# Attention scores as three accumulating 32-row matmuls per head, in place of one matmul over stacked operands

### What is the reference?

```
# 64 images -> 169 tokens of 128 each (8x8 patches, normalised over 10 shifted channels)
h = tok(x)
# attention, 8 heads of 16, plus 4 points of 3 coordinates per head
xn = layernorm(h)
logits = (q_s . k_s) * d**-0.5 - (qsq + ksq - 2 * q_p . k_p) * pscale
h = layernorm(h + softmax(logits) @ v_s @ wo + bo)
# 8 experts, each takes its 1024 best tokens, then scatter-add and a last layernorm
h = layernorm(h + ffn(h))
```

### What does the change do?

The spread matmuls, the stacked operands and the copies out of PSUM go. High and low parts of queries and keys stay in rings of four images, one head per 32 rows. The scores of a head are three matmuls that accumulate (high times high, high times low, low times high), each over the head's own 32 rows, which place it in one of four row groups of the array; the four heads of a group write four PSUM banks. The two ring tiles become one tile of four banks, so maxima and exponentials take two instructions of twice the size in place of four. The maxima are added to the high part of the queries, and the value copy moves from VectorE to ScalarE. The order on the queues is changed to suit.

```
-    ring = [ctx.enter_context(nc.psum_tensor(f"ring{n}", [KP, 2, 512], F32)) for n in range(2)]
+    heads4 = ctx.enter_context(nc.psum_tensor("heads4", [KP, 4, 512], F32))
...
+                for k, (st, mv) in enumerate(((0, 0), (0, 1), (1, 0))):
+                    for g in range(4):
+                        rows = slice(32 * g, 32 * g + 32)
+                        ins = mm(heads4[0:HT, g, t * TP:(t + 1) * TP],
+                                 of[st][rows, G * TP + t * HT:G * TP + (t + 1) * HT],
+                                 along[mv][rows, G * TP:(G + 1) * TP], start=(k == 0), stop=(k == 2))
+                return ins
+
+            def scores(G):
+
+                if G == 0:
+                    pe.wait_ge(s_ql, b + 1)
+                    pe.wait_ge(s_kl, b + 1)
+                    w(pe, *((s_e, 2 * a) if last else (s_m, 2 * b)))
+                else:
+                    w(pe, *((s_e, 2 * a + 1) if att else (s_m, 2 * b + 1)))
...
+            def scoresT(G):
+
+                if G == 0:
                     pe.wait_ge(s_q2, a + 1)
...
+                w(pe, *((s_m, 2 * b + G + 1) if score else (s_e, 2 * a + G)))
...
-            def to_operand(n, done, first, high, low):
-
-                for u in range(2):
-                    for k, part in enumerate((high, low)):
-                        ins = mm(ring[n % 2][:, u, 0:2 * TP], spread[:, first + k, 2 * n + u, :],
-                                 part[:].rearrange("p g c -> p (g c)"), start=(k == 0), stop=(k == 1))
-                ins.then_inc(done, 1)
...
-            if att:
-                scoresT(0)
-                scoresT(1)
+            if score:
+                scores(0)
...
+            if att:
+                scoresT(0)
+            if last:
+                pe.wait_ge(s_oT, i + 1)
+                w(pe, s_q2, min(b, NI) if isinstance(i, int) else b)
+                mm(b6[:, 0:TP], wo[:], oT[:], start=True, stop=True).then_inc(s_wo, 1)
...
+            if score:
+                scores(1)
...
             if att:
-                scoresT(3)
-            if att:
-                pe.wait_ge(s_e, 4 * a + 2)
+                pe.wait_ge(s_e, 2 * a + 1)
...
                 values(0, 0)
-            if score:
-                scores(2)
-                scores(3)
+                values(0, 1).then_inc(s_pv, 1)
             if att:
-                values(0, 1).then_inc(s_pv, 1)
+                scoresT(1)
...
                 ins.then_inc(s_mt, 1)
-            if proj:
-                spread_k(0)
-                spread_k(1)
             if att:
+                pe.wait_ge(s_e, 2 * a + 2)
+                values(1, 0)
                 values(1, 1).then_inc(s_pv, 1)
...
+            def maxima(G):
+                dve.wait_ge(s_S, 2 * b + G + 1)
+                V.tensor_reduce(mx[:, :, 4 * G:4 * G + 4].rearrange("p t g -> p g t"),
+                                heads4[0:HT, :, 0:2 * TP].rearrange("p g (t c) -> p g t c", t=2)[:, :, :, 0:TOK],
                                 AX.X, ALU.max, negate=True).then_inc(s_m, 1)
...
-                V.tensor_copy(qop[MAX_ROW:KP, i_par(r, 2)].rearrange("p g (k c) -> p (g k) c", k=2),
-                              b6[MAX_ROW:KP, 0:TP].unsqueeze(1).to_broadcast([KP - MAX_ROW, HEADS, TP])).then_inc(s_q2, 1)
+                V.tensor_tensor(qhi[:, i_ring(r, 2), :], b6[:, 0:2 * TP], qhi[:, i_ring(r, 2), :],
+                                ALU.add).then_inc(s_q2, 1)
```

More of the change, by code:

```diff
@@ L41 @@
 SETUP = 8
[L42 to L50, removed]
+FILLS = 8
+MAX_ROW = 29
+PACK = {"columns": 12, "wq": 2 * KP, "wk": 2 * KP, "wv": KP, "wo": KP, "wr": NEXP, "ident": KP, "selm": KP, "cst": 4,
         "qcst": 64, "ps8": HEADS, "zwt": ZT}
@@ L124, in tower_tokens @@
     xT = sb("xT", [KP, 2, TP])
-    spread = sb("spread", [KP, 4, 4, KP], F32R)
     qmul = sb("qmul", [KP, 2 * KP])
[L127 to L132, removed]
+    qhi = sb("qhi", [KP, UN, 2 * TP], F32R)
+    qlo = sb("qlo", [KP, UN, 2 * TP], F32R)
+    khi = sb("khi", [KP, UN, 2 * TP], F32R)
+    klo = sb("klo", [KP, UN, 2 * TP], F32R)
     ksq = sb("ksq", [KP, 2, TP])
@@ L137, in tower_tokens @@
     mhi = sb("mhi", [HT, 2, HEADS], F32R)
-    mp = sb("mp", [HT, 2, KP])
+    mp = sb("mp", [HT, 2, 2, KP])
     pT = sb("pT", [HT, 2, 4, 2, TP])
@@ L177, in tower_tokens @@
     s_ql = sem("s_q_low")
[L178 to L181, removed]
     s_k = sem("s_k_psum")
@@ L278, in _ @@
     def _(pool):
-        fills = ((gx[:, :, :, TOK:TP], 0.0), (yT[:, :, TOK:TP], 0.0), (mp[:, :, 0:MAX_ROW], 0.0), (mp[:, :, MAX_ROW:KP], 1.0), (va[:, :, :, :, DH:DH + 1], 1.0),
-                 (mhalf[:], -0.5), (mv[:], 1.0), (ones[:], 1.0 / E), (npix[:], 1.0 / NPIX),
-                 (spread[:].bitcast(F32), 0.0))
+        fills = ((gx[:, :, :, TOK:TP], 0.0), (yT[:, :, TOK:TP], 0.0), (mp[:], 0.0), (va[:, :, :, :, DH:DH + 1], 1.0),
+                 (mhalf[:], -0.5), (mv[:], 1.0), (ones[:], 1.0 / E), (npix[:], 1.0 / NPIX))
         assert len(fills) == FILLS
@@ L348, in body @@
             a, b, p, c = i + 1, i + 2, i + 3, i + 4
-            def scoresT(n):
-                G, t = n // 2, n % 2
-                if n == 0:
-                    pe.wait_ge(s_q2, a + 1)
[L358 to L367, removed]
-                ins.then_inc(s_ST, 1)
@@ L385, in to_operand, with products @@
-            def to_operand(n, done, first, high, low):
-                for u in range(2):
-                    for k, part in enumerate((high, low)):
-                        ins = mm(ring[n % 2][:, u, 0:2 * TP], spread[:, first + k, 2 * n + u, :],
-                                 part[:].rearrange("p g c -> p (g c)"), start=(k == 0), stop=(k == 1))
-                ins.then_inc(done, 1)
+            def products(of, along, G, t):
+                for k, (st, mv) in enumerate(((0, 0), (0, 1), (1, 0))):
[5 more added lines that the diff above has]
+                return ins
@@ new lines, in scores @@
+            def scores(G):
[5 more added lines that the diff above has]
+                    w(pe, *((s_e, 2 * a + 1) if att else (s_m, 2 * b + 1)))
+                at = i_ring(r, 2)
+                for t in range(2):
+                    ins = products((qhi[:, at, :], qlo[:, at, :]), (khi[:, at, :], klo[:, at, :]), G, t)
+                ins.then_inc(s_S, 1)
@@ L393, in convolution @@
+            def scoresT(G):
+                if G == 0:
+                    pe.wait_ge(s_q2, a + 1)
+                w(pe, *((s_m, 2 * b + G + 1) if score else (s_e, 2 * a + G)))
+                at = i_ring(r, 1)
+                for t in range(2):
+                    ins = products((khi[:, at, :], klo[:, at, :]), (qhi[:, at, :], qlo[:, at, :]), G, t)
+                ins.then_inc(s_ST, 1)
             def convolution(par, versions):
@@ L397, in convolution @@
                 return ins
-            def spread_q(n):
-                if n == 0:
-                    pe.wait_ge(s_ql, p + 1)
-                if score:
[L403 to L410, removed]
             def values(G, t):
@@ L439, in body @@
                 convolution(i_par(r, 4), (4,)).then_inc(s_cv, 1)
[L440 to L444, removed]
             if proj:
@@ L450, in body @@
                 ins.then_inc(s_q, 1)
-            if score:
-                scores(1)
+            if att:
[4 more added lines that the diff above has]
+                mm(b6[:, 0:TP], wo[:], oT[:], start=True, stop=True).then_inc(s_wo, 1)
             if proj:
-                w(pe, *((s_s, i + 1) if last else (s_kl, p)))
+                w(pe, *((s_s, i + 1) if last else (s_q2, b)))
+                w(pe, s_kl, p)
                 for G in range(2):
@@ L481, in body @@
                 ins.then_inc(s_sb, 1)
-            if att:
-                scoresT(2)
             if proj:
@@ L527, in body @@
                 w(pe, s_kl, p + 1 if proj else 0)
-                for t in range(2):
-                    ins = nc.tensor.transpose(b6[:, half(t)], mp[:, t, :], ident[0:HT, 0:HT])
+                for G in range(2):
+                    for t in range(2):
+                        ins = nc.tensor.transpose(b6[:, G * TP + t * HT:G * TP + (t + 1) * HT], mp[:, t, G, :],
+                                                  ident[0:HT, 0:HT])
                 ins.then_inc(s_mt, 1)
-            if proj:
-                spread_k(0)
-                spread_k(1)
             if att:
+                pe.wait_ge(s_e, 2 * a + 2)
+                values(1, 0)
                 values(1, 1).then_inc(s_pv, 1)
@@ L548, in body, with exponentials @@
             a, b, p, c = i + 1, i + 2, i + 3, i + 4
-            def exponentials(n):
-                G, t = n // 2, n % 2
-                act.wait_ge(s_ST, 4 * a + n + 1)
+            def exponentials(G):
+                act.wait_ge(s_ST, 2 * a + G + 1)
                 w(act, s_pv, 2 * a - 1 + G)
[L554 to L563, removed]
+                activation(pT[:, G].rearrange("p g t c -> p g (t c)"), heads4[0:HT, :, 0:2 * TP], ACT.Exp).then_inc(s_e, 1)
```

(73 more changed lines are left out.)

### What does the profiler show before the change?

One profiled execution on the slowest core, in us unless ns is written; L12 is line 12 of the kernel. 1 busy time (PEld: TensorE's weight loads), 2 busy tenths in 40 slices (PEclk: granted clock), 3 DMA queues, 4 the chain that ended last, 5 costly groups with the idle time before them and its releaser, 6 DMA issues. The chain is left out here.

```text
span 1445.5 us, 31766 instructions
## 1 busy us (share of the span) xinstructions
PE 1202.2 (83%) x10805; PEld 1150.5 (80%) x10805; DVE 956.2 (66%) x3126; ACT 610.6 (42%) x1217; POOL 431.0 (30%) x563
## 2 busy tenths in 40 slices
PE   5999999999999999999999999999801158777700
PEld 4999999999999999999999999999701146565500
DVE  4677777787777777777787777677447744432325
ACT  0554554554555554554555554455200023223207
POOL 3322122122213212122222213210000037777755
PEclk8999999999999999999999999999655579889955
DMA  4000000000000000000100100000070003333345
GB/s 135 1 7 27 8 26 6 27 26 8 26 5 26 21 12 27 6 26 5 28 26 5 28 5 8 7 7 7 9 239 19 0 23 68 53 54 51 50 110 220
DMA packets 55302, 52.16 MB, mean 36 GB/s; under 512 B 18783, under 2 KB 50464, under 8 KB 55000
## 3 DMA queue, kind: packets, MB, share of 16 engines
q1 hardware_dynamic: 43992, 43.17, 9.9%
q0 software_dynamic: 11264, 8.40, 4.4%
HBM read 35.58 MB, written 21.50 MB: 39 GB/s over the span
## 5 line engine op out<-in xcount | busy, mean ns | idle before, releaser
L418 PEld LDWEIGHTS bank<-va,pT 85*85 85x85 f32 (+1 forms) x4096 | 346.2, 157 | 0.4
L418 PE MATMUL bank<-va,pT 85*85 85x17 f32 (+1 forms) x4096 | 342.1, 226 | 0.0
L308 POOL TENSOR_TENSOR rs<-ve,mhalf 85x4 f32<-85x4 f32 x68 | 68.2, 1003 | 791.1 <-DVE ve L677 791.1
L698 DVE TENSOR_REDUCE smax<-ring 85x4 f32<-85x676 f32 x256 | 207.5, 850 | 36.5 <-PE ring L380 36.4
L554 ACT ACTIVATE pT<-ring 85x680 f32<-85x680 f32 x256 | 187.2, 732 | 84.9 <-PE ring L365 83.1
L560 ACT ACTIVATE qop<-ring 128x680 fp32r<-128x680 f32 x128 | 88.8, 736 | 237.5 <-PE ring L389 237.3
L779 DVE CAST qop<-bank 32x1360 fp32r<-32x1360 f32 x64 | 101.1, 1580 | 93.6 <-PE bank L529 93.6
L396 PE MATMUL bank<-gx,tokpack 128*128 128x170 f32 x640 | 142.8, 342 | 1.7 <-ACT stat L586 1.7
L380 PE MATMUL ring<-kop,qop 128*85 128x170 f32 x1024 | 131.5, 261 | 0.1
L365 PE MATMUL ring<-qop,kop 128*85 128x170 f32 x1024 | 128.1, 258 | 0.8 <-DVE qop L779 0.4
L298 POOL TENSOR_TENSOR gx<-xz,tokpack 128x169 f32<-128x169 f32 x256 | 124.5, 516 | 0.0
(11 more groups left out here) (208 smaller groups left out, 2270.3 us busy)
## 6 DMA issues: line engine op xcount, KB each, us to landing
xz<-in_xz SPq DMA_DIRECT2D x64, 182.5 KB, 2.7
acc_rows<-h_rows SPq DMA_DIRECT2D x1, 5408.0 KB, 21.0
fin<-acc_rows SPq DMA_DIRECT2D x7, 768.0 KB, 5.8
out_tokens<-fout SPq DMA_DIRECT2D x7, 768.0 KB, 3.4
w<-in_W SPq DMA_DIRECT2D x16, 256.0 KB, 3.2
h_rows<-h SPq DMA_DIRECT2D x64, 42.5 KB
h_rows<-h SPq DMA_DIRECT2D x64, 42.0 KB
tokpack<-in_tokpack SPq DMA_DIRECT2D x1, 1165.0 KB, 6.9
```

The lines of the kernel that those rows point to most:

```text
L418: ins = mm(b5[0:HT, at:at + DH + 1], pT[0:n, G, h % 4, k, half(t)], va[0:n, i_par(r, 1), k, h, :], start=(k == 0), stop=(k == 1))
L698: V.tensor_reduce(mx[:, t, 4 * G:4 * G + 4].rearrange("p (u g) -> p u g", u=2), ring[n % 2][0:HT, :, 0:2 * TP].rearrange("p u (g c) -> p u ...
```

### How fast was the old version?

| | |
|---|---|
| time, median of 3 | 1449.54 us |
| span of the profiled execution | 1445.5 us |
| PE busy | 1202.2 us (83%), 10805 matmuls |
| weight loads busy | 1150.5 us (80%) |
| VectorE busy | 956.2 us (66%) |
| ScalarE busy | 610.6 us (42%) |
| GpSimd busy | 431.0 us (30%) |

### What did the forecast say?

TensorE bounded the token stage before; afterwards a chain through VectorE and one four-bank buffer would. Its terms with two 1.1 us blocks gave 16.1 us per image, 0.7 us more over some 62 images: 1490 us, range 1395 to 1620.

### Faster or slower?

Slower: a run takes 17.5% more time than it did.

The changed kernel takes 1701.79 us (median of 4 runs, 1699.74 to 1707.35) against 1447.93 us of the kernel before on the same chip: ratio 1.1754, 95% interval 1.1733 to 1.1775. It is 254 us slower, 4.1 us for each of some 62 images.

What follows compares the result with a forecast made beforehand.

Steps and rivals of the forecast that it cites:

- every TensorE term: Token stage: score matmuls at 86 ns, spread matmuls at an estimated 172 ns, two value blocks at 1.32 us each.
- The likeliest case: Blocks of 24 score matmuls over 32 rows: row groups overlap partly, some 1.1 us per block, 1490 us in all.
- Full overlap: Score blocks: weights and products of all four row groups overlap, 0.5 us less per image, 1418 us; chance of faster 0.36.
- the forecast of slower: Whole kernel: the changed kernel takes longer than the one before, chance 0.57.
- about 12 us per image: TensorE's work in the token stage, if the four row groups run together, down from an image time of 15.43 us.
- 14.9 us (0.5 us blocks): Image time in the token stage if the four row groups run together, with two score blocks on the path.
- 16.1 us (1.1 us blocks): Image time in the token stage with partial overlap, two blocks on the path: 0.7 us more per image.
- the chain that runs through VectorE: Token stage: from normalised output through maxima, scores and value blocks to the next image, closed through one four-bank buffer.
- VectorE's term: VectorE's work per image in the token stage: 11.7 us falls to 10.2 without cast and value copy, with an add.
- the chain's sum: Image time: VectorE 10.2, value blocks and transposes 2.8, GpSimd power 1.0 less 0.5, handovers 0.4, plus two score blocks.
- the new add: VectorE's add in the token stage, a quarter of the 1.58 us cast's length, put at 0.4 us.

### Why was the prediction wrong?

**The main cause.** The change takes away the work that held TensorE's clock. In the token stage the granted clock falls from 0.98 to 0.72: TensorE, which sets the pace there, runs at half clock for, by estimate from this mean of 1.00 and 0.50, over half of the stage. Taking only the sixteen spread matmuls out of the kernel before, with four matmuls of 8 columns in their place, brought the clock to 0.78 and made that kernel slower, 1539.13 against 1449.08 us, with less to do. Putting 2.5 us of unused 128-row matmuls per image into the changed kernel, between its value blocks, brought its clock to 0.94 and made it faster, 1656.46 against 1701.79 us, with more to do; about the same time, at full clock, in matmuls of 17 columns left the clock at 0.69 (1964.95 us). The busy time of the profile does not tell the level: TensorE was busy 1015.13 of 1020 us in the run at clock 0.78 and 968.68 of 970 us in the kernel before at 0.98. By what rule the clock is granted was not shown.

**The step that failed: every TensorE term was priced at full clock.** The prediction took 86 ns per score matmul and 1.32 us per value block from a stage at 0.98 and kept them after taking 5.5 us of dense work per image (the spread matmuls and the full-row score matmuls) out of it. In the changed kernel two value blocks take 2.46 us at full clock and 4.6 us at half, and a group of four row-group matmuls 80 and 145 ns. No term of the sum, and no rival, had the clock in it.

**The overlap of the row groups was under-sized.** The likeliest case had a block of 24 row-group matmuls at 1.1 us, for partial overlap. It is 0.65 us at full clock: four matmuls take 80 ns, the time of one, and the first four 150 ns. Full overlap was the case in which the prediction saw 1418 us. So the forecast of slower was right by luck, for a reason that did not hold: the matmuls did overlap, and the kernel was slower all the same.

**TensorE, not the chain through VectorE, set the pace.** The prediction had TensorE's work fall to about 12 us per image and the image held at 14.9 us (0.5 us blocks) or 16.1 us (1.1 us blocks) by the chain that runs through VectorE and the one four-bank buffer. In the changed kernel TensorE is busy for 1164.05 of the stage's 1220 us, and its waits come to 0.9 us per image. Its work did not fall to 12 us either: with the unused 128-row matmuls put in, an image at full clock took 17.3 us, TensorE busy for 16.63 of them, and without the 2.5 us of unused matmuls that leaves 14.2 us (a busy time that may hold short waits).

How long an image of the changed kernel would be at full clock was not measured. Of the unused matmuls, those between the last two value blocks (1.23 us) are on the path; those between the first two may be hidden, since TensorE waits for VectorE behind them in some images. Without them an image is, by estimate, 14.8 to 16.1 us, against 15.43 us before, so whether the predicted 14.9 us was right for full clock stays open. Over 62 images that is 39 us saved to 42 us lost at full clock, so of the 254 us lost the clock accounts, by this estimate, for some 212 to 293 us.

VectorE's term was sized short, though little hangs on it here, and three prices in the chain's sum were misread or guessed off: a value block took 1.17 us from its start to the next work's (603.36 to 604.53 us in the kernel before), not its shown 1.32 us, the value copy 0.42 us, not 0.3, and the new add 0.51 us, not 0.4. The prediction took 1.5 us per image off its work; it fell only from 11.7 to about 11.2 us (697.19 us over 62 images). Three small operations stretched: the scaling of the router's logits from 0.381 to 0.967 us, the split of the maxima from 0.159 to 0.489 and a copy from 0.171 to 0.281, together 1.0 us per image (means from 60 to 1000 us). One or the other now falls into GpSimd's `gx` products more fully than before. Timelines of VectorE and of GpSimd in the changed kernel:

```profile
609.87 0.16 DVE L696 TENSOR_TENSOR lg<-lraw,rs 85x16 f32<-85x16 f32 x1
...
627.80 1.23 DVE L696 TENSOR_TENSOR lg<-lraw,rs 85x16 f32<-85x16 f32 x1
```

```profile
610.14 0.54 POOL L287 TENSOR_TENSOR gx<-xz,tokpack 128x169 f32<-128x169 f32 x1
...
627.09 0.49 POOL L287 TENSOR_TENSOR gx<-xz,tokpack 128x169 f32<-128x169 f32 x1
627.53 1.93 POOL L289 TENSOR_TENSOR gx<-xz,tokpack 128x169 f32<-128x169 f32 x4
```

The scaling of the logits takes 1.23 us while GpSimd runs its products (from 627.80), and 0.16 us where it ends before they begin (from 609.87). That the two engines contend is read from this coincidence and was not tried by itself. The 1.07 us between the two are some two of GpSimd's products of 0.48 us each (1.93 us for four). What the engines contend for was not shown.

**What was not the cause.** TensorE's new waits: the kernel before with four more VectorE operations per image, which made TensorE wait as much (10.6 against 9.7 us in the same 216 us), kept a clock of 0.96 and took 1542.05 us. Nor the row-group form by itself: with full-row matmuls in the blocks the clock was still only 0.79. That one run took 1607.35 us, 94 us less than the changed kernel, so the blocks have a part in the loss. The order of the value blocks has a part too: kept apart in the changed kernel, they gave 1560.98 and 1568.46 us in two of four runs (stage clock 0.82) and 1600.02 and 1613.67 us in the others, some of the gain by a shorter chain.

**What stays open.** How much of the remaining difference between 0.72 and 0.78 or 0.79 is due to row-group matmuls doing less for the clock than full ones do in the same time was not separated. Nor was how much of the return to 0.94 is due to the added dense matmuls and how much to their place between the value blocks.

### What carries over to other kernels?

Work on TensorE that looks like overhead may be holding its clock: here the stage stood at 0.98 with the sixteen spread matmuls and at 0.78 with four of 8 columns in their place. Before counting dense matmuls as saved time, ask what is left beside them, and price the rest at half clock as a rival (here 4.6 us in place of 2.46 for two value blocks). After a change that relieves TensorE, read the granted clock of the stage first: a stage that is 95% busy and slower than before may only be clocked lower (here 1164.05 of 1220 us busy, at clock 0.72 against 0.98).

### What did the runs show that was not expected?

Less work took longer: the kernel before lost 90 us when 2.5 us of matmuls per image were taken from it. And four matmuls of 32 rows with their own weights of 85 columns cost the time of one (80 ns per four), their weight loads included; only the first four of a block take longer, 150 ns.
